# State-space attention and top-2 experts in one kernel: the order of the last loads, the last mask and the last rotation, and the split of the results

## The diff under test

The up weights of the last two sets (46 and 47) are issued one after the other, and what is left of both sets behind them. In the last tile, TensorE takes `project_out(13)` before `scores(14)`; VectorE takes `add_out(13)` and `mask(14)` before `shift_block(39)` (the last scaling), and `rotate(15)` behind it. The results are loaded, added and stored in parts of 4, 4, 5, 3 tiles instead of 4, 5, 4, 3.

```diff
-        PARTS = (0, 4, 9, 13, NT)
+        PARTS = (0, 4, 8, 13, NT)
...
-            def load(u):
-
-                b, slot, old = user(u), u % SETS, u - SETS
-                part = u - sets(b)[0]
+            def load_up(u):
+
+                slot, old = u % SETS, u - SETS
                 e = sp_.value_load(blk_e[0:1, expert(u):expert(u) + 1], min_val=0, max_val=NE - 1)
                 if old >= 0:
                     sp_.wait_ge(f["h3_psum"], user(old) + 1)
                 for n, w in enumerate((A_W1, A_W3)):
                     sp_.dma_start(w_up[:, slot, n, :], w[bass.ds(e, 1)].rearrange("o d f -> d (o f)"))\
                         .then_inc(up_in[slot], 16)
+                return e
+
+            def load_rest(u, e):
+
+                b, slot, old = user(u), u % SETS, u - SETS
+                part = u - sets(b)[0]
                 again(sp_, f["res_ready"], b - SLOTS + 1)
...
                     for u in sets(b):
-                        load(u)
+                        if u < NU - 2:
+                            load_rest(u, load_up(u))
+
+            last_two = [(u, load_up(u)) for u in (NU - 2, NU - 1)]
+            for u, e in last_two:
+                load_rest(u, e)
...
                 down(LAST + 2)
+                project_out(t - 2)
                 scores(t - 1)
-                project_out(t - 2)
                 inter(t - 1)
...
                 product(LAST + 2)
-                rotate(t)
                 norm_y(LAST)
                 norm_y(LAST + 1)
                 shift_block(LAST)
                 norm_y(LAST + 2)
                 shift_block(LAST + 1)
-                shift_block(LAST + 2)
                 add_out(t - 2)
                 mask(t - 1)
+                shift_block(LAST + 2)
+                rotate(t)
                 gate_y(t - 1)
```

## The program it belongs to

```python
def _L0_attn_ref(u, ...):
    K = _rope(Bn[:, :, None, :] + B_bias, theta)
    Q = _rope(Cn[:, :, None, :] + C_bias, theta)
    ...
    S1 = einsum('bcihn,bcjhn->bcijh', Qc, Kc) * g1c[:, :, None, :, :] * decay
    S2 = einsum('bcihn,bcjhn->bcijh', Qc, Kpc) * g2c[:, :, None, :, :] * decay
    y_intra = ...; y_inter = ...; Hprevs = ...   # within a chunk, and through the carried state
    y = (y_intra + y_inter).reshape(b, L, NHEADS, HEADDIM) + D[None, None, :, None] * x
    return (y * silu(z)).reshape(b, L, D_INNER) @ W_out

def _L0_ffn_ref(x, Wr, br, W1, W3, W2, gamma, beta):
    vals, idx = top_k(softmax(xf @ Wr + br), 2)
    combine = ...                                # the two weights, scaled to sum 1
    for ei in range(16):
        h = silu(xf @ W1[ei]) * (xf @ W3[ei])
        y = layernorm(h @ W2[ei]) * gamma[ei] + beta[ei]
        out = out + combine[:, ei:ei + 1] * y
    return out.reshape(b, n, d)

xn = layernorm(x)
x = x + _L0_attn_ref(xn, ...) + _L0_ffn_ref(xn, ...)
```

## The kernel as it stood

| | before |
|---|---|
| median of 3 runs | 269.35 us (268.0 to 269.67) |
| profiled execution, its own time | 267.9 us, span 266.2 us |
| granted TensorE clock, mean | 0.983 |
| busy PE, DVE, ACT, POOL | 243.9, 216.6, 147.2, 205.0 us |
| chain that ended last, by engine | PE 74%, DVE 10%, POOL 5%, ACT 3%, DMA 3%, issue 3% |
| DMA in 232 to 236, 236 to 238.7, 242 to 250 us | 213, 261, 27 GB/s |
| score mask of tile 14 on VectorE | starts 247.54, 0.68 us |
| norm of block 37 on VectorE | starts 243.01 |

### Its profile

How to read it: one execution, slowest core, us unless ns; L and a number is a source line. 1 busy time by engine, 2 the same in 40 slices (tenths; PEclk the granted TensorE clock), 3 DMA queues, 4 the chain that set the end, 5 groups by cost and what they waited for, 6 DMA issues and landing times.

```text
span 266.2 us, 7213 instructions
## 1 busy us (share of the span) xinstructions
PE 243.9 (92%) x2098; PEld 213.7 (80%) x2098; DVE 216.6 (81%) x589; ACT 147.2 (55%) x496; POOL 205.0 (77%) x276
## 2 busy tenths in 40 slices
PE   1999998899999999999999999999999999989620
PEld 0766975588998999899989988998999899968510
DVE  4857999978788989796989879688988896978465
ACT  1757998677465363756354645465373756360143
POOL 8738898858989988787898879789978887865600
PEclk9999999999999999999999999999999999999985
DMA  5550598765988889959777988798989988981195
GB/s 164 181 155 4 199 323 257 201 180 151 261 248 253 260 227 301 286 191 308 233 253 214 334 255 243 256 262 254 280 210 307 293 227 234 302 238 42 56 301 146
DMA packets 68278, 60.48 MB, mean 227 GB/s; under 512 B 6544, under 2 KB 52240, under 8 KB 68240
## 3 DMA queue, kind: packets, MB, share of 16 engines
q1 hardware_dynamic: 65680, 54.78, 68.4%
q0 software_dynamic: 2560, 5.25, 6.5%
HBM read 55.22 MB, written 4.78 MB: 225 GB/s over the span
## 4 chain that ended last, share of the span: by engine, by line
PE 74%; DVE 10%; POOL 5%; ACT 3%; DMA 3%; issue 3%; SPq 1%; ACTq 0%; POOLq 0%; DVEq 0%
PE bank L964 21%; PE bank L1010 11%; PE bank L959 6%; PE bank L905 5%; PE bank L897 4%; PE bank L845 3%; PE bank L1006 3%; PE bank L932 3%; PE bank L887 2%; PE bank L875 2%; PE bank L850 2%; PE bank L923 2%; PE bank L941 2%; DMA decay<-res_dram 2%; PE bank L950 2%
## 5 line engine op out<-in xcount | busy, mean ns | idle before, releaser
L964 PE MATMUL bank<-blkT,w_up 128*128 128x128 f32 x512 | 63.2, 276 | 1.9 <-issue 1.3
L964 PEld LDWEIGHTS bank<-blkT,w_up 128*128 128x128 f32 x512 | 60.0, 192 | 2.8 <-issue 1.7
L669 POOL DMA_INDIRECT res_dram<-xrow,sidx x40 | 41.2, 1031 | 11.1 <-issue 7.5
L619 POOL DMA_INDIRECT blk<-xn_dram,gidx x40 | 42.7, 1067 | 8.1 <-issue 7.2
L1010 PE MATMUL bank<-w,xrow 128*128 128x128 f32 x256 | 34.7, 279 | 0.0
L1229 ACT ACTIVATE xrow<-bank 128x512 f32<-128x512 f32 x40 | 24.3, 608 | 16.1 <-PE bank L964 11.8
L1010 PEld LDWEIGHTS bank<-w,xrow 128*128 128x128 f32 x256 | 31.0, 192 | 1.8 <-issue 1.6
L661 POOL TENSOR_TENSOR rstd<-mv,mhalf 128x1 f32<-128x1 f32 x40 | 24.6, 615 | 5.5 <-DVE mv L1563 5.0
L1551 DVE TENSOR_TENSOR xrow<-xrow,bank 128x512 f32<-128x512 f32 x40 | 27.1, 678 | 1.7 <-PE bank L964 1.1
L1187 ACT ACTIVATE kqT<-bank 128x512 f32<-128x512 f32 x16 | 9.6, 602 | 31.6 <-PE bank L875 31.5
L1474 DVE SCALAR_TENSOR_TENSOR kq<-sd,rms,bias_kq 128x512 f32<-128x512 f32 x32 | 22.7, 750 | 5.4 <-issue 4.8
(11 more groups left out here) (250 smaller groups left out, 616.4 us busy)
## 6 DMA issues: line engine op xcount, KB each, us to landing
w_up<-in_L_ffn_W_dram SPq DMA_DIRECT2D x96, 256.0 KB
w<-in_L_ffn_W_dram SPq DMA_DIRECT2D x48, 256.0 KB
e_row<-e_dram SPq DMA_DIRECT2D x12, 256.0 KB
decay<-l_dram SPq DMA_DIRECT2D x4, 512.0 KB, 5.6
gam<-in_L_ffn_gamma_dram SPq DMA_DIRECT2D x32, 64.0 KB
shift_y<-in_L_ffn_beta_dram SPq DMA_DIRECT2D x32, 64.0 KB
acc<-in_L_attn_u_dram SPq DMA_DIRECT2D x4, 256.0 KB, 3.6
xn_dram<-xrow SPq DMA_DIRECT2D x4, 256.0 KB, 5.4
```

The lines of the kernel that those rows point to most:

```text
L619: g.indirect_dma_start(out=blk[:, b % SLOTS, :], out_offset=None, in_=xn_dram, in_offset=bass.IndirectOffsetOnAxis(ap=gidx[:, entry(b):ent ...
L669: g.indirect_dma_start(out=res_dram, in_=res[:, b % HALF, :], in_offset=None, out_offset=bass.IndirectOffsetOnAxis(ap=sidx[:, entry(b):ent ...
L964: last = m(bank[out][:, c * P:(c + 1) * P], w_up[:, u % SETS, n, c * P:(c + 1) * P], blkT[:, b % 2, :], start=True, stop=True)
```

## Timing with the edit

The kernel needs nearly the same time, 0.48% less.

| | before | after |
|---|---|---|
| median of 20 runs | 268.22 us (266.04 to 270.68) | 266.89 us (266.32 to 268.19) |
| ratio after/before | | 0.9952, 95% interval 0.9935 to 0.9969 |
| profiled execution, its own time | 267.9 us, span 266.2 | 266.54 us, span 264.8 |
| granted TensorE clock, mean | 0.983 | 0.982 |
| idle time ahead of the up product of block 39 | 0.92 us | none |

The kernel is 0.48% faster, about 1.3 us (0.8 to 1.7 by the interval). The chain that ended last still goes through the last up products, the last norms and scatters, the load of the results and their sums.

What follows compares the result with a forecast made beforehand. The last tile's chain bounds the end: last up and down products, norm, last scatter, result loads, sums, output. Weights 0.92 plus rotation 0.3, parts about 0, give 1.2 us: 269.35 - 1.2 = 268.1 us, range 266.6 to 269.6.

Steps and rivals of the forecast that it cites:

- Late weights: Before block 39's up product: with 384 KB behind the last up loads instead of ahead, TensorE's 0.92 us idle goes.
- the users of the loads that had to stand back lose nothing: Last set's gamma, beta and down loads, now behind the last up pair: their later users lose nothing.
- The price of 1.5 to 1.8 us for those 384 KB: Load queue: one gamma, one beta, one down load at 213 to 261 GB/s take 1.5 to 1.8 us, over the idle time.
- Rotation behind the norms: VectorE, last tile: third last block's down product is ready 0.3 us before its norm; moving two rotation steps gives about 0.3 us.
- The mask ahead of the last scaling costs nothing: VectorE, last tile: over 1 us of slack before the last scatter against about 0.7 us of mask.
- The attention tail isn't what ends last: Last tile: keys are turned later than weights would allow, yet over a microsecond earlier than before; the tail doesn't end last.
- Parts of 4, 4, 5, 3 worth about 0: Loads and sums of results: thirteen tiles are needed up to the third part's landing in either split, so about 0.
- the sums take up the change of parts: End of kernel: five ScalarE scalings in place of four and one wider sum use up VectorE's spare time, about 0.

## Looking back

### Why the prediction was right

It forecast a gain of 1.2 us and the kernel gained 1.3 us (ratio 0.9952, 0.9935 to 0.9969). The time itself came out at 266.89 us where 268.1 was forecast; that difference is in the starting point, 269.35 us from three runs where twenty gave 268.22. The main cause of the gain: the up weights of the last expert block landed too late, TensorE stood idle for them, and the end of the kernel hangs on that point. With the up loads of the last two sets issued one after the other and nothing else changed, the idle time of 0.92 us was gone and the last scatter of results started 0.84 us earlier; the time of that kernel, 0.9994 (0.9961 to 1.0026) of the one before, is too wide to confirm it. With the last set's up loads moved behind its other loads instead, the idle time grew to 2.61 us, the last scatter came 3.21 us later and the kernel was 3.3 us slower, so a delay at this point does reach the end.

- **Late weights, forecast 0.92 us: right, with 0.84 us measured at the last scatter.** The step was that the last up loads, put ahead of the 384 KB that stood before them, land early enough to end the idle time. The idle time was 0.55, 0.92 and 1.16 us in three traces with the old order of loads and none in four with the new, so this term is an average over something that varies from one execution to the next. The up product of block 39 starts 1.08 us earlier, of which the product behind it on VectorE gets 0.82, since VectorE is busy until then with the first steps of the last tile's rotation. The forecast that the users of the loads that had to stand back lose nothing held: no wait for them appears. The price of 1.5 to 1.8 us for those 384 KB wasn't tested by itself: the change also issues the pair 2.8 us earlier (1.24 us before the first up product of block 37 in place of 1.56 after it), and moved the other way the pair is issued 2.12 us later, mostly because the sync engine waits 2.42 us for a buffer. With the pair issued early, in the old place and late, the idle time was 0, 0.55 to 1.16, and 2.61 us. The Trainium skill, "DMA: Bandwidth & Descriptors", section "Queues, rings and completion order", says that each DMA engine takes the descriptors of a ring in ring order, without a promise that they finish in that order. The idle times fit that, but no run here tells it apart from the earlier or later issue.
- **Rotation behind the norms, forecast about 0.3 us: the size came out, its reason didn't, and that is luck.** The step was that the norm of block 37 starts 0.3 us later than its data allow, so that moving the rotation gives 0.3 us, added to the gain from the weights. That norm did come earlier when the order of the engines was changed alone (1.14 us after its down product starts in place of 1.39). But the last scatter hangs on the norm of block 38, and with late weights TensorE delivers that block's down product only just before its norm: in the same run that norm starts 1.20 us after its down product in place of 1.25, and the way from the up product of block 39 to the last scatter became 0.04 us shorter (8.93 against 8.97). Only once the weights are early is VectorE, with the rotation where it was, what that norm waits for: the whole change with the rotation put back has its last scatter 0.34 us later (14.43 against 14.09 us from the first up product of block 37). The two terms aren't independent; the sum 0.84 + 0.33 = 1.17 us up to the last scatter (15.26 to 14.42 to 14.09 us) was right because both were done.
- **The mask ahead of the last scaling costs nothing: right.** In the changed kernel that scaling starts at 246.20 and ends 1.2 us before GpSimd takes the last scatter at 247.77; and the kernel that keeps the mask there, with the rotation put back, has its last scatter within 0.01 us of the kernel with only the up loads moved.
- **The attention tail isn't what ends last: right.** The mask of tile 14 came 2.4 us earlier, counted from the first up product of block 37 (11.80 against 14.16), and in the changed kernel the tail is done at 253.85, after which VectorE waits 0.41 us for the first results. With only the order of the engines changed, the mask came 1.0 us earlier and the end didn't follow.
- **Parts of 4, 4, 5, 3 worth about 0: not contradicted, and not settled.** With nothing but the parts changed, the kernel took 1.0007 of its time (0.9987 to 1.0028). From the third part's landing to the last sum the kernels with the new parts take 3.89 to 3.90 us and those with the old 3.89 to 4.06. So the step that the sums take up the change of parts held. Over the longer way from the last scatter to the last sum, the three traces with the new parts show 14.53, 14.85 and 14.91 us and five with the old 14.99 to 15.52. That hints at 0.1 to 0.5 us within the loads of the results, but loads of the same parts differ by as much from one trace to the next, and no run tells the two apart. It stays open.

### What to carry to other kernels

Idle time with no releaser in front of a product is worth a look at the queue that feeds it: name the last load it needs and what was issued ahead of it that could wait. Ask what binds next once that wait is gone; here it was a rotation of 0.7 us on which the end hadn't hung until then, and moving it, with the weights still late, was worth 0.04 us. When a change of well under 1% is to be taken apart, count from a mark that all traces share, since the times of a few runs can't tell 0.3 us.

### What the runs showed of the hardware that wasn't expected

- With the last up loads moved behind the other loads of their set, TensorE idled 2.61 us, and the end came later by more than that. The granted clock was 1.00 before the idle time and for 1.2 us after it, then at 0.50, the 1.2 GHz level, from 242.3 to about 245.7 us, and the two products in that time took 1.56 us longer. That is one trace. Idle times of 0.55 to 1.16 us at the same place left it at 1.00. The Trainium skill, "TensorE: Matmul & The Clock Gate", section "Part 1: The HAM clock gate (the "warmup" mystery)", says that this gate passes either the full 2.4 GHz or 1.2 GHz, and nothing between. This trace agrees, with 0.65 only as the mean of a stretch that holds the fall.
- The time that the sync engine takes to issue a load varies. A pair of up loads of 256 KB each took between 0.81 and 2.20 us. What sets it wasn't tested. In the trace after, one small load (beta of block 39) took 1.49 us to issue where it takes 0.38 otherwise, with nobody waiting for it.

```profile
234.97 0.37 SPq L452 DMA_DIRECT2D gam<-in_L_ffn_gamma_dram  x1
235.44 1.49 SPq L452 DMA_DIRECT2D shift_y<-in_L_ffn_beta_dram  x1
```
